# Query layer norm and projection as a stage of their own ahead of an attention loop

## What was changed

The queries of all batches are normalised, projected and split in nine groups of 1, 3 and then 4 batches (up to 400 tokens) ahead of step 0, together with K of batches 0 to 2, V of batches 0 and 1 and the row maxima of batch 0. The normalisation moves from VectorE to ScalarE (with scale and bias computed on GpSimd), the third part's subtractions run on groups, and the tiles lie in the space of weights that come later, so the feed-forward weights are loaded only when all query parts are done. In the steps no query work is left but the reading of qs. Step 0's first two score units wait for the last projection (they share its PSUM banks).

```diff
+Q_GROUPS = ((0, 1), (1, 3)) + tuple((b, 4) for b in range(4, B, 4))
+        qp = sb("qp", [128, 2, 4, 6, SQ], BF16)
+        XT_BANK, Q_BANK = 2, (3, 4)
...
-            for s in range(-3, 3):
+            for s in range(3):
                 edge(s)
...
+            def write_q(g):
+                first, n = Q_GROUPS[g]
+                sp.wait_ge(q_parts, g + 1)
+                sp.dma_start(qscr[first:first + n].rearrange("b r p q -> p (b r) q"),
+                             qp[:, g % 2, 0:n].rearrange("p b r q -> p (b r) q")).then_inc(qscr_out[g % 2], 16)
...
+                write_k(b1)
+                write_q(1)
+                load_context(At(0, 3))
+                load_x(5)
+                load_parts(b1)
+                load_residual(b0)
+                write_k(b2)
+                for g in (2, 3, 4):
+                    write_q(g)
+                    load_x(g + 4)
+                write_max(b0)
+                for g in range(5, NG):
+                    write_q(g)
...
+            def q_part1(g, half):
+                n = Q_GROUPS[g][1]
+                act.wait_ge(q_mm, 2 * g + half + 1)
+                if half == 0:
+                    wait(act, qscr_out[g % 2], 16 * (g // 2))
+                nc.scalar.activation(qp[:, g % 2, 0:n, half], psum[:, Q_BANK[half], 0:n * SQ].rearrange("p (b q) -> p b q", q=SQ), ACT.Identity,
+                                     bias=bq_s[:, half:half + 1]).then_inc(q_first, 1)
...
+            def q_slot(g):
+                for half in range(2):
+                    if g + 1 < NG:
+                        q_xnt(g + 1, half)
+                    q_part1(g, half)
+                q_part2(g)
+                if g + 2 < NG:
+                    q_normalise(g + 2)
...
+            def q_proj(g, half):
+                n = Q_GROUPS[g][1] * SQ
+                if half == 0:
+                    pe.wait_ge(xnt_ready, chunks_before(g + 1))
+                wait(pe, q_rest, 2 * (g - 1) + half + 1)
                 for c in range(CI):
+                    ins = mm(psum[:, Q_BANK[half], 0:n], wq_s[:, c, half * 128:(half + 1) * 128],
+                             xnt[:, g % 2, c, 0:n], start=(c == 0), stop=(c == CI - 1))
+                ins.then_inc(q_mm, 1)
...
+                for g in (2, 3, 4):
+                    q_slot(g)
+                for h in range(H):
+                    row_scores(b0, h)
+                    if h in (2, 5, 8, 11):
+                        g, half = 5 + h // 8, (h // 3) % 2
+                        q_transpose(g + 1, half)
+                        q_proj(g, half)
+                max_transpose(b0)
+                for t in range(NT):
+                    v_proj(b1, t)
+                for g in (7, 8):
+                    q_slot(g)
...
                 if u == 0:
                     pe.wait_ge(m_in[b.buf], (b.round + 1) * 32)
+                if u <= 1 and at_start(b):
+                    pe.wait_ge(q_rest, 2 * NG)
...
-                    if bl is not None and i == X_AT:
-                        x_transpose(bl)
-                    if bl is not None and i == Q_AT:
-                        q_proj(bl)
```

More of the change, by code:

```diff
@@ L67 @@
 FIRST_LN_AT = 12
+Q_GROUPS = ((0, 1), (1, 3)) + tuple((b, 4) for b in range(4, B, 4))
+NG = len(Q_GROUPS)
+QN = 4 * SQ
+NX = 5
 ROUTER_OPS = 19
@@ L95, in wait, with chunks, chunks_before, group_of_batch @@
         eng.wait_ge(sem, value)
+def chunks(g):
+    return -(-Q_GROUPS[g][1] // 2)
+def chunks_before(g):
+    return sum(chunks(i) for i in range(g))
+def group_of_batch(b):
+    return next(g for g, (first, n) in enumerate(Q_GROUPS) if first <= b < first + n)
 def at_start(b):
@@ L183, in build @@
         relu = spare[:, n_y:n_y + 2 * n_h].rearrange("p (a n) -> p a n", a=2)
+        up_flat, down_flat = (v[:].rearrange("p a b -> p (a b)") for v in (up_s, down_s))
+        xq = [up_flat[0:SQ, i * 4 * E:(i + 1) * 4 * E].rearrange("p (t e) -> p t e", t=4) for i in range(3)]
+        xq += [v[0:SQ] for v in (xin_even, xn2)]
+        xnt = down_flat[:, 0:2 * CI * QN].rearrange("p (a c n) -> p a c n", a=2, c=CI)
+        qr = down_flat[:, 2 * CI * QN:(2 * CI + 2) * QN].rearrange("p (b a q) -> p b a q", b=4, a=2)
         wk_raw, wv_raw = (spare[:, i * CI * E:(i + 1) * CI * E].rearrange("p (c n) -> p c n", c=CI) for i in range(2))
@@ L339, in load_context, with load_x @@
                 sp.dma_start(ctx_raw[:], ctx_t[b.n].rearrange("(c p) n -> p c n", p=128)).then_inc(ctx_in, 16)
[L341 to L350, removed]
+            def load_x(g):
+                first, n = Q_GROUPS[g]
+                wait(sp, xnt_mm, chunks_before(g - NX + 1) if g >= NX else 0)
+                sp.dma_start(xq[g % NX][:, 0:n], x[first * SQ:(first + n) * SQ, :].rearrange("(t p) e -> p t e", p=SQ)).then_inc(xq_in[g % NX], 16)
@@ new lines, in load_parts @@
+            def load_parts(b):
+                wait(sp, score_mm, UNITS * (b.n - 2))
+                sp.wait_ge(kscr_out[b.buf], (b.round + 1) * 16)
+                kv = kscr[b.n].rearrange("r (d h) k -> (r d) (h k)", h=H)
+                for lo, n in ((0, 3), (3, 2), (5, 1)):
+                    sp.dma_start(ks[b.buf][lo * D:(lo + n) * D, 0:H * SK], kv[0:n * D]).then_inc(ks_in[b.buf], 16)
+                if static(b.n) and b.n <= 4:
+                    g = group_of_batch(b.n)
+                    sp.wait_ge(qscr_out[g % 2], (g // 2 + 1) * 16)
+                for r in range(6):
+                    part = Q_PARTS[r]
+                    sp.dma_start(qs[r * D:(r + 1) * D, b.buf].rearrange("p h q -> p (h q)"),
+                                 qscr[b.n, 2 * part:2 * part + 2].rearrange("a (d h) q -> (a d) (h q)", h=H)).then_inc(qs_in[b.buf], 16)
@@ L351, in load_rest, with load_residual, write_max, load_ones @@
+            def load_residual(b):
+                wait(sp, xb_ready, b.n - 2)
+                sp.dma_start(xr[:, b.buf], x[bass.ds(b.n * SQ, SQ), :]).then_inc(xr_in[b.buf], 16)
+            def write_max(b):
+                sp.wait_ge(mrow_ready, b.n + 1)
+                for r in range(2):
+                    sp.dma_start(qs[ROWS + r:ROWS + r + 1, b.buf], mrow[:, r, :]).then_inc(m_in[b.buf], 16)
+            def load_ones():
                 sp.wait_ge(made, 5)
@@ L353, in load_rest, with all_q_written @@
                     sp.dma_start(ks[i][ROWS:MROWS], ks[0][ROWS:MROWS]).then_inc(ones_in, 16)
+            def all_q_written():
+                for i in range(2):
+                    sp.wait_ge(qscr_out[i], 16 * len(range(i, NG, 2)))
             def step(bl, bv, bm, be, bf):
[L356 to L360, removed]
-                if bv is not None:
[L363 to L373, removed]
+                if bl is not None and not at_end(bl):
+                    load_context(bl + 1)
+                if bv is not None:
+                    load_parts(bv)
                 if bm is not None:
-                    wait(sp, xb_ready, bm.n - 2)
-                    sp.dma_start(xr[:, bm.buf], x[bass.ds(bm.n * SQ, SQ), :]).then_inc(xr_in[bm.buf], 16)
+                    load_residual(bm)
                 if bl is not None:
[L378 to L381, removed]
+                    write_k(bl)
                 if bf is not None:
@@ L385, in step, with startup @@
                 if bm is not None:
-                    sp.wait_ge(mrow_ready, bm.n + 1)
-                    for r in range(2):
-                        sp.dma_start(qs[ROWS + r:ROWS + r + 1, bm.buf], mrow[:, r, :]).then_inc(m_in[bm.buf], 16)
+                    write_max(bm)
+            def startup():
+                b0, b1, b2 = (At(0, i) for i in range(3))
+                load_context(b0)
+                sp.dma_start(wk_raw, wk.rearrange("(c p) n -> p c n", p=128)).then_inc(wk_in, 16)
+                load_bias(bk_s, bk, bk_in)
+                load_x(0)
+                sp.dma_start(wq_s[:], wq.rearrange("(c p) n -> p c n", p=128)).then_inc(weights_in, 16)
+                load_bias(bq_s, bq, weights_in)
+                load_context(b1)
+                load_x(1)
+                sp.dma_start(wv_raw, wv.rearrange("(c p) n -> p c n", p=128)).then_inc(wv_in, 16)
+                load_x(2)
+                write_k(b0)
+                load_context(b2)
+                write_q(0)
+                load_x(3)
+                load_parts(b0)
+                load_ones()
+                load_consts()
+                load_x(4)
+                write_k(b1)
[11 more added lines that the diff above has]
+                    write_q(g)
             x2_v = x2scr[first_of(2) * 128:TOK, :].rearrange("(g t p) e -> g p t e", t=GT, p=128)
@@ L423, in load_bias @@
                     sp.dma_start(dst[:, half:half + 1], src.rearrange("(a p o) -> a p o", p=128, o=1)[half]).then_inc(done, 16)
[L425 to L431, removed]
+            startup()
+            phase1(sp, step, {1: load_ffn_weights, 2: all_q_written, B - 3: load_first, B: load_second})
             for i in range(3):
@@ new lines, in q_norm @@
+            def q_norm(g):
```

(269 more changed lines are left out.)

146 lines of the change are left out of this document (50 added, 96 removed).

## The program it belongs to

```python
def reference(...):
    def xattn(query, ctx):                        # query (32, 100, 256), ctx (32, 361, 256)
        Q, K, V = heads(query @ Wq + bq), heads(ctx @ Wk + bk), heads(ctx @ Wv + bv)
        attn = softmax(einsum('bhqd,bhkd->bhqk', Q, K) / sqrt(16))
        return merge(einsum('bhqk,bhkd->bhqd', attn, V)) @ Wo + bo
    x = x + tanh(g_xattn[0]) * xattn(layernorm(x), ctx_1024)
    # 8 experts of width 128, two per token, and a shared one of width 512
    x = x + tanh(g_ffn[0]) * ffn(layernorm(x))
    return x
```

## Where the time went without the edit

| what | value |
|---|---|
| median of 3 executions | 809.51 us |
| the profiled execution, its span | 812.14 us, 810.3 us |
| busy: PE, DVE, ACT, POOL | 737.3, 548.9, 511.7, 400.8 us |
| DMA queue, share of 16 engines | 57.0%, 100.89 MB in 93572 packets |
| first score matmul of batch 0 on the chain that ended last | 51.94 us |
| ACT eviction of 128x400 to SBUF (exponential), mean | 510 ns |
| DVE row maximum of 100x361, mean | 528 ns |

### One profiled run, no edit

One profiled execution on the slowest core, in us unless ns is written; L12 is line 12 of the kernel. 1 busy time (PEld: TensorE's weight loads), 2 busy tenths in 40 slices (PEclk: granted clock), 3 DMA queues, 4 the chain that ended last, 5 costly groups with the idle time before them and its releaser, 6 DMA issues.

```text
span 810.3 us, 24665 instructions
## 1 busy us (share of the span) xinstructions
PE 737.3 (91%) x8306; PEld 636.1 (78%) x8306; DVE 548.9 (68%) x1351; ACT 511.7 (63%) x1185; POOL 400.8 (49%) x451
## 2 busy tenths in 40 slices
PE   3689699999999999989999999978889999999997
PEld 3567588878878888877878787757788898989996
DVE  2466467766776776777677676665685958677675
ACT  3355567766776766667676766565565666575663
POOL 7454455554555555455555545212454546464543
PEclk8789899999999999999999999997999999999999
DMA  5999978887988888798788988600010110101000
GB/s 149 179 180 261 193 158 182 183 192 164 187 186 160 192 176 184 175 173 195 152 191 171 189 178 165 150 12 26 6 40 2 46 37 17 53 0 52 0 27 26
DMA packets 93617, 101.48 MB, mean 125 GB/s; under 512 B 35384, under 2 KB 86912, under 8 KB 90496
## 3 DMA queue, kind: packets, MB, share of 16 engines
q1 hardware_dynamic: 93572, 100.89, 57.0%
HBM read 71.39 MB, written 29.21 MB: 124 GB/s over the span
## 4 chain that ended last, share of the span: by engine, by line
PE 63%; DVE 17%; issue 6%; DMA 5%; ACT 4%; SPq 3%; POOL 2%; ACTq 0%; DVEq 0%; POOLq 0%
PE psum L987 9%; PE psum L1101 8%; PE psum L924 7%; PE psum L1087 7%; PE psum L907 7%; PE psum L974 7%; PE psum L963 7%; DVE negmax L710 5%; DMA qs<-mrow 4%; PE psum L1015 3%; PE psum L945 3%; ACT probs L557 3%; DVE probs L866 2%; PE psum L1074 1%; PE psum L997 1%
## 5 line engine op out<-in xcount | busy, mean ns | idle before, releaser
L710 DVE TENSOR_REDUCE negmax<-psum 100x1 f32<-100x361 f32 x512 | 257.3, 528 | 115.0 <-PE psum L907 112.7
L557 ACT ACTIVATE probs<-psum 128x400 f32<-128x400 f32 x384 | 180.4, 510 | 50.6 <-PE psum L974 48.1
L907 PE MATMUL psum<-ks,qs 96*100 96x361 bf16 x512 | 164.2, 332 | 17.8 <-DVE negmax L710 11.1
L512 POOL TENSOR_TENSOR sq_lo<-sq,sq_hi 128x512 fp32r<-128x512 f32 (+2 forms) x84 | 99.0, 1180 | 110.4 <-ACT sq_hi L659 110.4
L974 PE MATMUL psum<-qs,ks 98*128 98x100 bf16 x1536 | 133.9, 209 | 16.6 <-ACT probs L557 7.7
L974 PEld LDWEIGHTS psum<-qs,ks 98*128 98x128 bf16 x1536 | 99.6, 99 | 55.7 <-ACT probs L557 25.5
L866 DVE SCALAR_TENSOR_TENSOR probs<-psum,cw,probs 128x256 f32<-128x256 f32 x200 | 83.4, 476 | 55.9 <-PE psum L1101 55.4
L654 ACT ACTIVATE probs<-psum 128x512 f32<-128x512 f32 (+2 forms) x84 | 46.4, 553 | 73.5 <-PE psum L1087 73.2
L907 PEld LDWEIGHTS psum<-ks,qs 96*100 96x100 bf16 x512 | 63.8, 125 | 35.8 <-DVE negmax L710 29.2
L1101 PE MATMUL psum<-down_hi,sq_hi 128*128 128x256 f32 x300 | 85.9, 286 | 6.3 <-DVE probs L866 2.5
L464 POOL TENSOR_TENSOR ctx_lo<-ctx_raw,ctx_hi 128x722 fp32r<-128x722 f32 x31 | 49.5, 1596 | 72.5 <-ACT ctx_hi L539 72.5
(11 more groups left out here) (129 smaller groups left out, 1732.5 us busy)
## 6 DMA issues: line engine op xcount, KB each, us to landing
kscr<-kp SPq DMA_DIRECT2D x32, 541.5 KB, 6.6
ks<-kscr SPq DMA_DIRECT2D x32, 541.5 KB, 6.8
ctx_raw<-in_ctx_t SPq DMA_DIRECT2D x32, 361.0 KB, 3.4
ks<-kscr SPq DMA_DIRECT2D x32, 361.0 KB, 7.8
qs<-qscr SPq DMA_DIRECT2D x192, 50.0 KB, 7.1
ks<-kscr SPq DMA_DIRECT2D x32, 180.5 KB, 8.8
qscr<-qp SPq DMA_DIRECT2D x32, 150.0 KB, 5.6
xl<-in_x SPq DMA_DIRECT2D x32, 100.0 KB
```

The costliest lines, as they stand in the source:

```text
L512: nc.gpsimd.tensor_tensor(sq_lo[:, j % 3, 0:n], sq[:, j % 2, 0:n], sq_hi[:, j % 3, 0:n], ALU.subtract).then_inc(lo_ready, 1)
L557: nc.scalar.activation(probs[0:KT, i], psum[0:KT, SCORE_BANK[i % 2], 0:HPU * SQ], ACT.Exp, scale=SCALE).then_inc(exp_ready, 1)
L710: nc.vector.tensor_reduce(negmax[:, h:h + 1], psum[0:SQ, ROW_BANK[h % 2], 0:SK], axis=AX_X, op=ALU.max, negate=True).then_inc(max_ready, 1)
L907: mm(psum[0:SQ, ROW_BANK[h % 2], 0:SK], qs[0:ROWS, b.buf, h], ks[b.buf][0:ROWS, h * SK:(h + 1) * SK], start=True, stop=True).then_inc(row_ ...
```

## Measured

New time over old: 1.089, so slower.

The changed kernel takes 883.14 us, the median of four executions (880.29 to 886.14), against 810.94 us before (four executions, counting the one that ran beside it). The ratio is 1.089, 95% interval 1.083 to 1.095: slower by 72 us, where 12 us less had been predicted.

A forecast was written before the change was run, and what follows sets the result against it. The prediction took TensorE to bound the steady stretch: 36 us gained in the loop, 24 us lost at the start, so 12 us less, with a little given back at the weight load: 799 us, range 778 to 826.

The forecast's parts named there:

- The start, forecast 24 us later: Ahead of the first attention step: first scores near 75 us instead of 51.9, the third step some 24 us later.
- about 4.5 us of ScalarE a group: Query stage: ScalarE adds nine operations for each group, at the 510 ns of its 400-column eviction.
- 1.3 us of transfer time: Startup: DMA time for one batch's query write; 32 of them make 42 us, and x some 11 us.
- the row it names: Profile row for the first 20 us: some 2.9 MB took 0.54 of the DMA time.
- strongest way to slower: Startup: if a query write's extra 3.6 us is mostly transfer time, some 60 us more, kernel about 832 us.
- Its 3.6 us a write: Query writes: one lands in 5.8 us where a tiny transfer lands in 2.2 us.
- the sum: Whole kernel: 36 us gained in the loop, 24 us lost at the start, so 12 us less.
- The loop, forecast 36 us less: Some 29 steps of about 15.7 us: about 1.25 us back in each, of 1.37 us TensorE work a batch.
- TensorE bounds the steady stretch: Steady stretch: TensorE busy 95.6 of 100 us at full clock, VectorE and ScalarE 70 us, DMA share 0.82.
- transfers in front of the loop: Startup: 4.8 MB of query parts in 200-byte pieces and 3.2 MB of x, with DMA share already 0.91 from 20 to 40 us.

## Afterwards

### Why the prediction was wrong

The main cause of the 72 us: the query stage for batches 4 to 31 stands in front of the first attention step and almost none of it is hidden. Without it, with only the queries of batches 0 to 3 prepared ahead, the changed kernel took 798.53 us; with it 883.14 us. It costs 84.6 us. The lighter loop returns about 20 us, and the short stage for batches 0 to 3 takes part of that back, so that 12 us are left of it.

**The start, forecast 24 us later, came 89 us later.** The step that failed put the first scores near 75 us, on a sum of transfer time and about 4.5 us of ScalarE a group, as if the groups overlapped. They did not: the first scores came at 135.96 us, and the groups followed each other in 13.6 us. The programs of the engines close a ring. GpSimd computes the normalisation of group g+2 only after the third part of group g, and TensorE transposes that group before it projects group g+1, so one group is under way at a time, through every engine in turn. Two runs show the ring: with the normalisation of the later group moved ahead of the split two groups followed each other in 8.2 us and the kernel took 867.76 us; with the writes made long, and the DMA share at 0.17, the groups still took 13.8 us each. The DMA share of 0.00 from 100 to 116 us came not from the ring but from an order of the issuing queue: ready writes stood in the queue behind the row maxima, and with them issued ahead of the maxima the share there was 0.45 while the groups still came every 13 to 16 us.

What the 85 us are made of, by the ratios to the kernel before, each on its own chip: 1.089 for the changed kernel, 1.0504 with the normalisation moved ahead and both orders of the issuing queue put right, 1.0258 with the writes in long runs as well, and 0.9833 with only batches 0 to 3 prepared ahead. Each difference times 810.6 us gives a part, uncertain by some 5 us:

| part | us |
|---|---|
| orders: the ring, x behind the writes, writes behind the row maxima | 31 |
| query writes in 200-byte pieces, once the orders are right | 20 |
| the rest of the stage, with groups of about 7.5 us | 34 |

The shares depend on the order in which the parts are taken away: long writes alone took 15 us off the changed kernel. What the last 34 us consist of was not taken apart further.

**The price of the writes.** The prediction put 1.3 us of transfer time on the query parts of one batch, as what the other transfers of the first 20 us left over; the row it names gives only their sum, and no rate for the others. A write of four batches lands in 9.5 us where a tiny transfer lands in 1.8, so 7.7 us, or an estimated 1.9 us a batch. The prediction's strongest way to slower had been exactly these writes, with 60 us more at the start and the kernel at about 832 us. (Its 3.6 us a write would make 115 us for 32 batches; how the rest would be hidden it does not say.) The direction was right and the mechanism only second: with the writes in long runs and nothing else changed the kernel took 867.9 us. Much of what they cost lies at the end of the stage, where two of them had stood behind the wait for the row maxima in the one issuing queue. With these two issued ahead of it, the kernel took 874.02 us.

**The clock was left out of the sum.** In the stretch from 60 to 80 us the mean granted clock is 0.60, with waits of TensorE for each group's normalisation; in the loop, busy 92.75 of 100 us, it is 1.00. A record of a 400-column fp32 matmul takes 2.71 / 4 = 0.68 us in that stretch, and 1.37 / 4 = 0.34 us at 93.84 us in the same stage: TensorE's levels of 1.2 and 2.4 GHz. The Trainium skill says in TensorE: Matmul & The Clock Gate, Part 1, that the throttled state is the default and that activity releases it; the trace agrees, with 0.60 in the stage full of waits and 1.00 in the loop. The low level is part of a group's 13.6 us: half a projection takes 2.71 us where it took 1.37 us at the higher level, and four transposes take 0.67 us (at 78.59 us) where they took 0.34 us (at 93.49 us), so an estimated 1.7 us or more. It did not set the period: with only the order of the normalisations changed, and TensorE's work as it was, two groups came 8.2 us apart.

**The loop, forecast 36 us less, gave about 20.** The step that failed took the busy time of the projections and transposes, 25.8 us and 8.4 us in 400 us, so 1.37 us a batch, as time that the end would get back. The chain of waits of the kernel before, over one step, and then of the one after:

```profile
310.34 0.44 PE psum L997 x4
...
314.93 0.87 PE psum L945 x8
...
325.93 0.44 PE psum L997 x4
```

```profile
303.44 0.44 PE psum L1258 x4
...
318.35 0.44 PE psum L1258 x4
```

This step took 15.59 us before and 14.91 us after, 0.68 us less. The eight projections, busy for 1.03 us a batch, are 0.87 us on the chain, the rest overlapping with their neighbours; the score matmuls around them took 0.19 us more of the chain once they were gone. The two transposes were worth nothing, as the timeline of TensorE shows, first before and then after (start, us, engine, line, operation, and in brackets the idle time before):

```profile
313.38 0.34 PE L936 MATMUL psum<-ident,xn 100*128 100x100 f32 x2
313.91 0.35 PE L974 MATMUL psum<-qs,ks 98*128 98x100 bf16 x4 [0.19 <-ACT probs L557]
```

```profile
307.01 0.35 PE L1235 MATMUL psum<-qs,ks 98*128 98x100 bf16 x4 [0.36 <-ACT probs L657]
```

They had stood in a gap in which the scores wait for ScalarE's exponentials anyway; without them TensorE is idle for 0.36 us instead of 0.19, and in both kernels these scores start 3.57 us after the step opens (313.91 - 310.34, 307.01 - 303.44). Over the whole rest of the kernel, from step 3 on, the gain was 21.5 us.

**What was right.** TensorE bounds the steady stretch and still does, busy 92.75 of 100 us after the change; and transfers in front of the loop were rightly named as the risk.

### What to carry to other kernels

A stage that is moved in front of a pipeline costs its latency, and not its busy time, until something runs beside it: follow one tile through the program order of every engine and ask which operation of the next tile may start before this one has ended. If the preparation of a later tile stands behind the last operation of an earlier one, all engines idle in turn; the sign is one operation after the other on the chain of waits, and a period that stays when the transfers get lighter (13.6 us at a DMA share of 0.83, 13.8 us at 0.17). A DMA share of zero in the middle of such a stage asks another question: which issue at the head of the queue waits for a semaphore while ready transfers stand behind it. And work that fills a gap in a bound loop is worth its piece on the chain of waits, not its busy time.

### What the runs showed of the hardware

Writes in 200-byte pieces fill the DMA engines at less than half the rate: from 116 to 134 us the share is 1.00 at 90 GB/s, while the loop moves 168 GB/s at a share of 0.81. The Trainium skill gives in DMA: Bandwidth & Descriptors, Specifications, at least 512 bytes as the size for line rate; the trace agrees for 200 bytes, and no run tried a size between 200 and 4,800. Making them runs of 4,800 bytes lowered the share from 60 to 80 us from 0.83 to 0.17, and yet moved the kernel by only 15 us as long as the orders stood.
